# Message layers over unpadded chunks: products per pair of chunk and target block, rows copied from the gather ring by ScalarE

**Profile.** The page is one execution under the profiler, slowest core; times in us unless marked ns, Lnnn a source line. Parts: engine busy times, 40 slices in busy tenths (PEclk is TensorE's granted clock), DMA queues, the critical chain, the costliest instruction groups (busy, mean ns, idle before and its releaser), DMA issues. The chain is left out here.

```text
span 14268.8 us, 158857 instructions
## 1 busy us (share of the span) xinstructions
PE 7641.2 (54%) x34918; PEld 5539.3 (39%) x34919; DVE 6527.6 (46%) x18936; ACT 1322.1 (9%) x3594; POOL 7368.6 (52%) x7692
## 2 busy tenths in 40 slices
PE   0002455552149577766655565556555655388876
PEld 0002344431026444434444354434444444233454
DVE  7336544411015356644444344434444444345564
ACT  0000000000001100001000100010001000133342
POOL 5772466635740255564666566655665666355400
PEclk9999766775569788777766776777667776589888
DMA  1000233211000223322333233323332333211203
GB/s 59 19 1 1 73 90 91 80 48 42 2 6 21 64 78 83 82 67 68 88 86 88 67 88 87 87 67 86 87 87 68 85 87 87 55 19 21 19 13 99
DMA packets 518779, 873.27 MB, mean 61 GB/s; under 512 B 180375, under 2 KB 355656, under 8 KB 517579
## 3 DMA queue, kind: packets, MB, share of 16 engines
q0 software_dynamic: 323968, 674.90, 18.3%
q1 hardware_dynamic: 194635, 196.60, 4.3%
HBM read 771.76 MB, written 105.62 MB: 61 GB/s over the span
## 5 line engine op out<-in xcount | busy, mean ns | idle before, releaser
L308 POOL DMA_INDIRECT p_layers_place<-nodesC,p_layers_idx x4160 | 3940.7, 947 | 2944.1 <-issue 1573.0
L393 PE MATMUL p_layers_bank<-p_layers_hots,p_layers_place 128*128 128x128 f32 x16640 | 3407.5, 365 | 2859.7 <-DVE agg L379 1577.0
L393 PEld LDWEIGHTS p_layers_bank<-p_layers_hots,p_layers_place 128*128 128x128 f32 x16640 | 2894.0, 258 | 3463.5 <-issue 1974.9
L379 DVE TENSOR_TENSOR agg<-agg,p_layers_bank 128x256 f32 x4160 | 1753.2, 421 | 2321.4 <-issue 900.8
L369 DVE TENSOR_SCALAR p_layers_hots<-iota,p_msg_edges 128x128 f32<-128x128 f32 x3328 | 994.0, 363 | 736.4 <-issue 594.7
L308 POOL DMA_INDIRECT p_gather_rows<-xn,p_gather_idx x832 | 788.2, 947 | 824.4 <-ACT p_gather_idx L302 589.3
L263 POOL DMA_INDIRECT listC<-h x782 | 777.2, 994 | 521.7 <-issue 252.6
L393 PE MATMUL p_agg_bank<-p_agg_hot,p_gather_rows 128*128 128x128 f32 x3328 | 692.5, 377 | 584.6 <-DVE agg L379 389.4
L263 POOL DMA_INDIRECT listA<-h x782 | 813.1, 1040 | 344.5 <-issue 341.0
L493 PE MATMUL p_ffn_y<-p_ffn_w,p_ffn_hid 128*128 128x256 f32 x2352 | 589.2, 411 | 714.1 <-issue 644.5
L263 POOL DMA_INDIRECT listD<-recD,rowD x512 | 493.4, 964 | 786.7 <-issue 786.7
(11 more groups left out here) (382 smaller groups left out, 7975.1 us busy)
## 6 DMA issues: line engine op xcount, KB each, us to landing
p_layers_place<-nodesC,p_layers_idx POOLq DMA_INDIRECT x4160
nodesC<-p_layers_place SPq DMA_DIRECT2D x24, 896.0 KB, 4.3
part_y<-rows SPq DMA_DIRECT2D x21, 896.0 KB
p_ffn_old<-part_y SPq DMA_DIRECT2D x21, 896.0 KB
p_gather_rows<-xn,p_gather_idx POOLq DMA_INDIRECT x832
p_ffn_acc<-x SPq DMA_DIRECT2D x14, 896.0 KB
x<-p_ffn_acc SPq DMA_DIRECT2D x14, 896.0 KB, 4.1
listA<-h POOLq DMA_INDIRECT x782
```

What stands on the lines that cost most here:

```text
L308: nc.gpsimd.indirect_dma_start(out=self.rows[s][:, u, :], out_offset=None, in_=self.table, in_offset=bass.IndirectOffsetOnAxis(ap=self.idx ...
L379: nc.vector.tensor_tensor(to, to, prod, ALU.add).then_inc(self.added[u], 1)
L393: ins = nc.tensor.matmul(self.bank[u][:, f * P:(f + 1) * P], self.g.rows[s][:, u, f * P:(f + 1) * P], self.hot[s][:, u, :], start=True, st ...
```

**Starting point.**

- time, median of 3 runs (lowest, highest): 14233.05 us (14210.85, 14253.61)
- the profiled execution's own time, its span: 14270.82 us, 14268.8 us
- granted TensorE clock, mean: 0.762
- PE busy; weight loads; VectorE; ScalarE; GpSimd: 7641.2; 5539.3; 6527.6; 1322.1; 7368.6 us
- gathers of the layers (L308): number, first and last start: 4160, 4987.3 and 12150.6 us
- sums of the layers (L379): number, busy, mean: 4160, 1753.2 us, 421 ns
- DMA: packets, moved: 518779, 873.27 MB

**Task.**

```python
deg = segment_sum(ones, col);  dinv = where(deg > 0, deg ** -0.5, 0)
norm = dinv[row] * dinv[col]
for l in range(5):
    edge_fea = concatenate([edge_attr[:, 3:] @ ew1[l], edge_attr[:, 0:3] @ ew2[l]], -1)
    msg = norm[:, None] * (h[row] + edge_fea)
    agg = segment_sum(msg, col)
    h = relu(concatenate([h, agg], 1) @ mlp_w[l] + mlp_b[l])
    h = batch_norm(h, bn_g[l], bn_b[l]);  h = relu(h) if l != 4 else h
```

**Modification.** The target windows' lists are no longer padded: the edges are packed into 784 chunks (`NQ`), and a chunk can hold edges of several windows. The layers gather 784 chunks each. Matrices, products and sums run over up to 832 pairs of chunk and window (`PairAggregate`). `PackedSort` makes the tables: for each pair its window, the slot of its chunk in the ring, how many sets must have landed, and for each set of slots how many pairs must have been copied before it is free. `Spread` makes the target column for each pair. ScalarE copies each pair's rows from its slot into one of two halves (`near`) of four pairs, SyncE passes on the landings and loads the indices of each set by DMA from `edges`. In the first of the five layers ScalarE makes the scaled edge attributes, too. Sixteen of the later sort's scatters (`NORM_D`) move to the phase ahead of the layers.

```diff
 NC2 = chunks_of(E2)
 FIRST_A = 128
 PARTS_C = (0, 160, 138)
-PART_D, NORM_D, FIRST_D, PER_D = 40, 60, 40, (80, 58, 58, 58)
+PART_D, NORM_D, FIRST_D, PER_D = 40, 76, 40, (80, 58, 58, 58)
 EVERY, RINGS = 8, 3
 RA, RC, RD = 3, 6, 2
+NQ = -(-E1T // SU) * SU
+PAIR_ROW, PAIR_SLOT, PAIR_LAND, PAIR_FREE = 32, NC1, 2 * NC1, 2 * NC1 + NC1 // U
+PAIR_WORK, PAIR_Q, PAIR_W = 2500, 3400, 4300
 class Chain:
+class PackedSort(Sort):
+        super().__init__(sp, sh, T, NQ, key, rec, row, tables[:, 0:NC1], one)
+        self.slots, self.landed = tables[:, PAIR_SLOT:PAIR_SLOT + NC1], tables[:, PAIR_LAND:PAIR_LAND + NC1 // U]
+        self.freed, self.work = tables[:, PAIR_FREE:PAIR_FREE + NQ // U], tables[:, PAIR_WORK:PAIR_WORK + NC1]
+    def _lengths(self, nc, link):
+        link(nc.vector.tensor_copy(self.len_f, self.all))
...
+    def _tables(self, nc, dve, link):
+        sh, ends, row = self.sh, self.ends[:, 1:NT + 1], slice(PAIR_ROW, PAIR_ROW + 1)
...
+        link(nc.vector.tensor_scalar(self.ended, sh.chunkrow[0:NT, 0:NC1], self.cols[:, 0:1], None, ALU.is_ge))
+        nc.vector.sem_inc(self.after_done, 1)
+        dve.wait_ge(self.winsum, START + 2)
+        link(nc.vector.tensor_scalar(self.pair_w, self.wide[:, 0:NC1], float(NT - 1), float(P), ALU.min, ALU.mult))
+        link(nc.vector.tensor_scalar(self.cw, self.wide[row, 0:NC1], float(NT - 1), None, ALU.min))
+        nc.vector.sem_inc(self.rows_done, 1)
+        dve.wait_ge(self.winsum, START + 4)
+        link(nc.vector.scalar_tensor_tensor(self.pair_q, sh.chunkrow[:, 0:NC1], 1.0 / P, self.wide[:, 0:NC1], ALU.mult,
+                                            ALU.subtract))
+        nc.vector.sem_inc(self.rows_done, 1)
+        link(nc.vector.tensor_scalar(self.pair_q, self.pair_q, float(NQ - 1), None, ALU.min))
+        link(nc.vector.tensor_copy(self.work, self.pair_q[row, :]))
+        link(nc.vector.tensor_scalar(self.slots, self.work, SU - 1, None, ALU.bitwise_and))
+        link(nc.vector.tensor_scalar(self.landed, self.work[:, U - 1:NC1:U], 2, None, ALU.arith_shift_right))
+        link(nc.vector.tensor_scalar(self.landed, self.landed, 1.0, None, ALU.add))
+        dve.wait_ge(self.winsum, START + 5)
+        link(nc.vector.scalar_tensor_tensor(self.freed, sh.chunkrow[row, 0:NQ:U], 1.0 / P, self.wide[row, 0:NQ // U],
+                                            ALU.mult, ALU.add))
...
     return [w for four in loads for w in four]
+def numbers_of(nc, engine, table, at, n, high):
+    return nc.values_load_multi_w_load_instructions(
+        table[0:1, ds(at, n)], engines=[engine], min_val=0, max_val=high,
+        skip_runtime_bounds_check_because="PackedSort makes it from counts of windows and chunks")[1]
 class Gather:
+class FromList(Gather):
+    def __init__(self, sp, nchunks, nodes, words, table, width, place):
+        super().__init__(sp, nchunks, nodes, words, table, width, place=place)
+        self.ready = [sp.sem(f"listed{s}", dma=True) for s in range(S)]
+    def pool_set(self, nc, pool, it, s):
+        pool.wait_ge(self.ready[s], it * 16 + 16)
+        hold(pool)
+        for u in range(U):
+            nc.gpsimd.indirect_dma_start(
+                out=self.rows[s][:, u, :], out_offset=None, in_=self.table,
+                in_offset=bass.IndirectOffsetOnAxis(ap=self.idx[s][:, u:u + 1], axis=0)).then_inc(self.here[s], 16)
+class PairAggregate(Aggregate):
...
+    HALVES = 2
+    def __init__(self, sp, sh, g, sort_tables, agg, agge, place, weight, listed, by, flat):
+        super().__init__(sp, sh, g, None, rows[:, 0:NC1], agg, agge, place=False, by=by)
+        self.turns, self.flat, self.listed = NC1 // SU, flat, listed
+        self.slots, self.land = rows[:, PAIR_SLOT:PAIR_SLOT + NC1], rows[:, PAIR_LAND:PAIR_LAND + NC1 // U]
+        self.free = rows[:, PAIR_FREE:PAIR_FREE + NQ // U]
+        self.place, self.weight = place, weight
+        self.near = [sp.sb(f"near{h}", [P, U, TW]) for h in range(self.HALVES)]
+        self.attr = [sp.sb(f"attr{h}", [P, U, 4]) for h in range(self.HALVES)]
+        self.raw = sp.sb("raw", [P, SU, RC])
+        self.raw_here = [sp.sem(f"raw_here{s}", dma=True) for s in range(S)]
+        self.landed, self.copied, self.attr_made = sp.sem("landed"), sp.sem("copied"), sp.sem("attr_made")
+    def _matrices(self, nc, dve, it, i, s, edge_terms):
+        dve.wait_ge(self.g.used, START + it * SU + s * U)
+        hold(dve)
+        if edge_terms:
+            windows = windows_of(nc, mybir.EngineType.DVE, self.cw, i * SU + s * U, U)
+        for u in range(U):
+            c = i * SU + s * U + u
+            place, weight = self.place[:, ds(c, 1)], self.weight[:, ds(c, 1)]
             if edge_terms:
-                ins = nc.tensor.matmul(self.bank[u][0:4, D:D + P], self.attr[s][:, u, :], self.hot[s][:, u, :],
+                ins = nc.vector.scalar_tensor_tensor(self.hot[s][:, u, :], self.sh.iota, place,
+                                                     self.by[:, ds(windows[u] * P, P)], ALU.is_equal, ALU.mult,
+                                                     accum_out=weight)
+            else:
+                ins = nc.vector.tensor_scalar(self.hot[s][:, u, :], self.sh.iota, place, weight, ALU.is_equal,
+                                              ALU.mult)
+        ins.then_inc(self.hot_ready, 1)
+    def pe_set(self, nc, pe, it, s, edge_terms):
+        near, attr = self.near[s % self.HALVES], self.attr[s % self.HALVES]
+        pe.wait_ge(self.hot_ready, START + it * S + (s + 1))
+        for u in range(U):
+            pe.wait_ge(self.copied, START + it * SU + (s * U + u + 1))
+            pe.wait_ge(self.added[u], START + it * S + s)
+            if edge_terms:
+                pe.wait_ge(self.attr_made, START + it * SU + (s * U + u + 1))
+                pe.wait_ge(self.edge_added, START + it * SU + (s * U + u + 1))
+            for f in range(FB):
+                ins = nc.tensor.matmul(self.bank[u][:, f * P:(f + 1) * P], near[:, u, f * P:(f + 1) * P],
+                                       self.hot[s][:, u, :], start=True, stop=True)
+            if edge_terms:
+                ins = nc.tensor.matmul(self.bank[u][0:4, D:D + P], attr[:, u, :], self.hot[s][:, u, :],
                                        start=True, stop=True)
             ins.then_inc(self.g.used, 1)
+    def act(self, nc, act, l, edge_terms, zero):
+        with act.Fori(0, self.turns) as i:
+            it = l * self.turns + i
+            land = numbers_of(nc, mybir.EngineType.Activation, self.land, i * S, S, NQ // U)
+            for s in range(S):
+                near, attr = self.near[s % self.HALVES], self.attr[s % self.HALVES]
+                slots = numbers_of(nc, mybir.EngineType.Activation, self.slots, i * SU + s * U, U, SU - 1)
+                act.wait_ge(self.g.used, START + it * SU + (s * U + AHEAD - (self.HALVES - 1) * U))
+                act.wait_ge(self.landed, (land[s] & 255) + (START + l * (NQ // U)))
+                for u, slot in enumerate(slots):
+                    nc.scalar.copy(near[:, u, :], self.flat[:, ds(slot * TW, TW)]).then_inc(self.copied, 1)
+                if edge_terms:
+                    act.wait_ge(self.copied, START + it * SU + (s * U + U))
+                    hold(act)
+                    for u, slot in enumerate(slots):
+                        nc.scalar.activation(attr[:, u, :], self.raw.rearrange("p t w -> p (t w)")[
+                            :, ds(slot * RC + 2, 4)], ACT.Identity, bias=zero[:, 0:1],
+                                             scale=near[:, u, D:D + 1]).then_inc(self.attr_made, 1)
+    def sp(self, nc, sp, l, edge_terms):
+        def relay(i, s):
+            sp.wait_ge(self.g.here[s], (l * self.g.turns + i) * (16 * U) + 16 * U)
+            hold(sp)
+            if edge_terms:
+                sp.wait_ge(self.raw_here[s], i * 16 + 16)
+                hold(sp)
+            nc.sync.sem_inc(self.landed, 1)
+        def give(i, s, done):
+            sp.wait_ge(self.copied, done + (START + l * NC1))
+            hold(sp)
+            if edge_terms:
+                sp.wait_ge(self.attr_made, done + START)
+                hold(sp)
+            sp.dma_start(self.g.idx[s], self.g.edges[:, ds(i * SU + s * U, U)]).then_inc(self.g.ready[s], 16)
+            if edge_terms:
+                sp.dma_start(self.raw[:, s * U:(s + 1) * U, :],
+                             self.listed[:, ds(i * SU + s * U, U), :]).then_inc(self.raw_here[s], 16)
+        for s in range(S):
+            if s == S - 1:
+                relay(0, 0)
+            give(0, s, 0)
+        with sp.Fori(1, self.g.turns) as i:
+            free = numbers_of(nc, mybir.EngineType.SP, self.free, i * S - (S - 1), S, NC1)
+            for s in range(S):
+                relay(i - 1 if s < S - 1 else i, (s + 1) % S)
+                give(i, s, free[s] & 1023)
+        for s in range(1, S):
+            relay(self.g.turns - 1, s)
 def group_rows(table, g):
...
```

(82 more changed lines are left out.)

112 lines of the change are left out of this document (78 added, 34 removed).

**After the run.** The kernel now needs 4.2% more time.

| | before | after |
|---|---|---|
| time, median (lowest, highest) | 14242.33 us (14210.85, 14276.05) | 14838.19 us (14793.21, 14881.12) |
| ratio, 95% interval | | 1.042 (1.0402 to 1.0439) |
| span of the profiled execution | 14268.8 us | 14831.0 us |
| first gather of the layers | 4987 us | 5024 us |
| first to last gather of each layer, us | 1365, 1277, 1274, 1281, 1277 | 1504, 1376, 1377, 1373, 1368 |

The span grew by 562 us. The loops of the layers account for 524 of them, the pauses between layers for 18, what stands ahead of the layers for 37, and what follows them is 17 shorter. The tables and the moved scatters are thus no part of the answer.

What follows compares the result with a forecast made beforehand. The prediction took the layers as bound by the ring's round trip, between a stalling GpSimd and a late VectorE, not by either engine's work. 14233 - 300 - 430 + 60 = 13563, forecast 13570 us, range 12950 to 14400 us.

Steps and rivals of the forecast that it cites:

- 240 gathers fewer give 300 us, as the gather paces the layers: In the five layers, 5 x 48 gathers removed at 1.25 us each save 300 us.
- A third of the 1280 us in which GpSimd waits for slots goes, since slots come free at the copy instead of the product: In the five layers, earlier free slots take away 430 us of GpSimd's slot wait of about 1280 us.
- 4160 copies on an engine that is idle are off the path: In the layers, copies added on ScalarE, idle 4988 us of four layers, were given no cost.
- Tables and spread add 60 us: Outside the layers, making the tables and the spread adds an estimated 60 us.
- The strongest way to slower: In the ring, relay and index DMA cost 2.6 us more per four sets: 637 us, 14630 us; chance of slower 0.20.
- The lower end of 12950 us takes the whole slot wait away: Range's fast end, 12950 us: GpSimd's whole slot wait in the layers, about 1280 us, was taken as gone.

Runs made afterwards that it cites:

- early indices: The changed kernel with SyncE loading each set's indices one turn ahead into a second buffer; 14508.51 us, ratio 1.0204 to the kernel before.

**Why the prediction was wrong.**

The forecast was 13570 us, faster; the kernel takes 14838 us, 4.2% slower, outside the range of 12950 to 14400 us. The main cause is that the change puts two more stages into the ring of slots, and each of them alone costs about what the whole change lost. Bringing the indices by DMA in the kernel before cost 3.3% (473 us); copying the landed rows on ScalarE ahead of the products, in four of five layers, cost 3.2% (459 us).

- *240 gathers fewer give 300 us, as the gather paces the layers.* Right. Leaving 260 gathers out of the kernel before gave 349 us, so 240 are worth 322 us, and with the copy stage in place leaving them out still gave 300 us.
- *A third of the 1280 us in which GpSimd waits for slots goes, since slots come free at the copy instead of the product.* This is the step that failed. The steps of over 2.6 us between gathers held 1219 us beyond the normal 1.25 us before and 1995 us after. What frees a slot is a chain: TensorE's count, ScalarE's copies, SyncE's DMA, the gather. ScalarE waits for the count of two sets back, which itself comes late, and the chain behind it grew from 0.94 to 3.92 us in the waits looked at. With four copied sets in place of two the time stayed at 14837 us, so leave to copy earlier doesn't help.
- *4160 copies on an engine that is idle are off the path.* Wrong. ScalarE is idle still (5807 us before its copies), but the copy stage alone cost 459 us. With it, the next gather into a used slot started 2.46 us after ScalarE went on, against 0.94 us before, and TensorE waited 513.5 us for copies that it had not needed before. Idle time of an engine says nothing of the latency that it adds to a ring.
- *Tables and spread add 60 us.* The first gather comes 37 us later and the end after the last is 17 us shorter, about 20 us net.
- *The strongest way to slower: the index DMA on the round trip, 637 us, time 14630 us.* Right in mechanism and near in size: 473 us alone, 330 us when taken out of the change. The sum behind 13570 us had it at nothing, with a chance of 0.20 for slower, although the trace of the kernel before has GpSimd waiting for slots 592 times. What it lacked to reach 14838 us is the copy stage.
- *The lower end of 12950 us takes the whole slot wait away.* By the prediction's own terms that would be 14233 - 300 - 1280 + 60 = 12713 us. The outcome lies at the other end and doesn't hang on this.

Taken singly the parts add up: -322 + 473 + 459 + 20 = +630 us, measured +596 us. Layer 0 isn't in the copy stage's run; there the change cost 139 us, and the index DMA alone 85. The sum is thus a check of size, not a proof that the parts are independent: taken out of the full change the DMA gave 330 us and not 473. Nor does a hop reach the time in full: in the kernel before, the way from index to gather grew by about 1.5 us (0.95 to 2.43), which at 463 waits would be some 690 us, and the run lost 473.

Which side of the copy stage costs, the later gather or the later product, is open. So is why VectorE comes late, which the prediction had without a reason: over all sums, the time from when both the product and VectorE's previous instruction were done to the sum's start was 2284 us before and 3391 us after. The records show TensorE's counts coming late and VectorE's own register and semaphore instructions taking 0.70 us in the layers, 1382 times with early indices and 503 times with a small memset after each gather; with the gathers of the changed kernel 2 us apart the lateness was 724 us and VectorE's 0.70 us instructions were gone. What holds them up isn't shown. Lateness doesn't explain the loss by itself either: the copy stage alone lost 3.2% with the lateness of the kernel before (2285 us).

**What to carry to other kernels.**

In a ring whose refill waits for its slots, count the engines and DMAs between "used" and "refilled" before counting what they do: a hop through an idle engine or a small DMA is paid wherever the refill is waited for, and here 2.4 us of DMA cost more (473 us) than 5.8% fewer gathers gave (322 us). If an index or a table must come by DMA, load it a turn ahead and let only a semaphore mark the free slot; here that took 330 us off. Where an engine waits much longer than its releaser worked, compare the releaser's end with the wait's end before deciding what paces the loop.

**What the runs showed of the hardware.**

Counts that TensorE adds to a semaphore came up to 15 us after its matmul's modelled end, in bursts some 0.06 us apart, while GpSimd issued indirect gathers every 1.25 us; with a gather each 2.0 us and a wait after each, sums followed by 0.17 us on the mean. In the layers of the same kernels many register and semaphore instructions of VectorE and SyncE took 0.70 us, where about 0.04 to 0.05 us is their median: 1589 of VectorE's before the change and 1346 after it, and none with the gathers 2.0 us apart. And work added to GpSimd, a memset of 0.22 us after each gather, brought the ratio to the kernel before from 1.0204 to 1.0037, each taken against the kernel before on the same chip, the two on different chips.
